# Sine attention: a filter with one ScalarE pass less, turned weights copied and rounded on ScalarE, and a new order of the two streams

## The reference, cut to the layer that changes

The program is a patch embedding and four pairs of attention and feed-forward layers on 8 sequences of 164 tokens and 64 features. The change acts in the fourth attention, the sine attention: scores are damped by a factor that depends on an integer remainder, go through a softmax, and the softmax weights are multiplied by a function made of a sine, an exponential and a cosine.

## Time and profile before

| | before |
|---|---|
| timed runs, median (lowest to highest) | 1230.77 us (1229.37 to 1239.6) |
| profiled execution | 1225.17 us |
| span in its trace | 1223.4 us |
| PE busy | 881.5 us (72%) |
| DVE busy | 834.6 us (68%) |
| ACT busy | 496.6 us (41%) |
| POOL busy | 158.1 us (13%) |
| chain that ended last: PE, DVE, ACT, issue | 43%, 29%, 8%, 6% |

### The profile page before, as it was taken

One profiled execution on the slowest core, in us unless ns is written; L12 is line 12 of the kernel. 1 busy time (PEld: TensorE's weight loads), 2 busy tenths in 40 slices (PEclk: granted clock), 3 DMA queues, 4 the chain that ended last, 5 costly groups with the idle time before them and its releaser, 6 DMA issues.

```text
span 1223.4 us, 18489 instructions
## 1 busy us (share of the span) xinstructions
PE 881.5 (72%) x6776; PEld 566.4 (46%) x6776; DVE 834.6 (68%) x1866; ACT 496.6 (41%) x1061; POOL 158.1 (13%) x182
## 2 busy tenths in 40 slices
PE   3676776858877887796848878888845577546587
PEld 2233344343646564573634654233524454345465
DVE  8875775536757724836755565656998779988755
ACT  1642652112130153153414212223895548964433
POOL 1440541010001010012314200000000000000000
PEclk7896895859987987987959787979775557855588
DMA  7000000000000000000000000000000000000000
GB/s 229 3 1 1 1 0 1 1 1 0 2 1 1 2 3 1 2 2 1 1 0 1 2 2 1 1 1 1 1 1 1 1 1 1 1 1 1 1 7 6
DMA packets 3003, 8.59 MB, mean 7 GB/s; under 512 B 1593, under 2 KB 1593, under 8 KB 2721
## 3 DMA queue, kind: packets, MB, share of 16 engines
q1 hardware_dynamic: 2914, 7.41, 2.0%
HBM read 7.08 MB, written 0.34 MB: 6 GB/s over the span
## 4 chain that ended last, share of the span: by engine, by line
PE 43%; DVE 29%; ACT 8%; issue 6%; POOL 2%; DVEq 0%; ACTq 0%; POOLq 0%
PE banks L2869 3%; PE banks L2682 3%; PE banks L1148 3%; PE banks L2697 2%; DVE ffn_maxima L1845 2%; PE banks L1905 2%; PE banks L1267 2%; PE banks L1626 2%; DVE attn_damp L3178 1%; DVE attn_peak L3130 1%; PE banks L2056 1%; PE banks L1781 1%; DVE attn_e L3122 1%; PE banks L2883 1%; PE banks L1796 1%
## 5 line engine op out<-in xcount | busy, mean ns | idle before, releaser
L587 POOL TENSOR_TENSOR sums<-sums,neg_half 82x4 f32<-82x4 f32 x44 | 47.9, 1101 | 654.1 <-DVE sums L544 654.1
L2869 PE MATMUL banks<-attn_diag,attn_e 82*82 82x82 f32 x512 | 64.6, 302 | 34.9 <-DVE attn_diag L3140 19.2
L2883 PE MATMUL banks<-attn_frac,attn_vals 82*64 82x82 f32 x512 | 42.5, 349 | 59.0 <-DVE attn_frac L3183 59.0
L2869 PEld LDWEIGHTS banks<-attn_diag,attn_e 82*82 82x82 f32 x512 | 59.1, 213 | 50.0 <-issue 26.2
L2883 PEld LDWEIGHTS banks<-attn_frac,attn_vals 82*64 82x64 f32 x512 | 35.9, 224 | 66.4 <-DVE attn_frac L3183 33.2
L707 POOL TENSOR_TENSOR mamba_drive<-mamba_spread_b,mamba_dtx 128x328 f32<-128x328 f32 x64 | 56.5, 887 | 72.1 <-DVE mamba_dtx L967 38.1
L986 DVE TENSOR_TENSOR_SCAN mamba_state<-banks,mamba_drive 128x328 f32<-128x328 f32 x64 | 53.4, 834 | 13.7 <-ACT banks L869 8.1
L3288 ACT ACT_TABLE_LOAD x27 | 34.6, 1283 | 53.7 <-PE banks L796 18.6
L770 PE MATMUL banks<-mamba_prod,p_embed 128*128 128x328 f32 x128 | 50.4, 480 | 4.1 <-DVE mamba_y L977 3.6
L2998 ACT ACTIVATE attn_e<-attn_e,attn_peak 82x164 f32<-82x164 f32 x128 | 53.3, 418 | 0.1
L2906 PE MATMUL banks<-attn_kf,attn_qf 64*82 64x164 f32 x256 | 33.3, 393 | 25.5 <-DVE attn_e L3122 24.5
(11 more groups left out here) (422 smaller groups left out, 2358.8 us busy)
## 6 DMA issues: line engine op xcount, KB each, us to landing
p_rest<-p_rest_dram SPq DMA_DIRECT2D x1, 2476.0 KB
low<-p_low_rest_dram SPq DMA_DIRECT2D x1, 1524.5 KB
patches<-p_patches_dram SPq DMA_DIRECT2D x3, 288.0 KB, 3.9
p_pairs<-p_pairs_dram SPq DMA_DIRECT2D x1, 514.0 KB
p_scan<-p_scan_dram SPq DMA_DIRECT2D x1, 419.5 KB
p_narrow_rest<-p_narrow_rest_dram SPq DMA_DIRECT2D x1, 381.0 KB
h<-p_text_dram SPq DMA_DIRECT2D x2, 164.0 KB
out_dram<-h SPq DMA_DIRECT2D x4, 82.0 KB
```

The source lines that it names most:

```text
L587: pool.tensor_tensor(sums, sums, half, ALU.pow).then_inc(rstd_ready, 1)
L2869: last = pe.matmul(ps[SCALED + par][0:TP, (2 * c + t) * TP:(2 * c + t + 1) * TP], e[:, i, par, c, t * TP:(t + 1) * TP], diag[:, j % 2, 2 * ...
L2883: last = pe.matmul(ps[OTHER + tile % 2][par * D:(par + 1) * D, 0:TP], vals[:, 2 * (tile // 2) + t, hd * D:(hd + 1) * D], frac[:, j % STEPS ...
```

```diff
@@ -167,7 +167,7 @@
     w.A = sb("A", [DI, NST])
     w.bias3 = sb("bias3", [3, 2, 8 * D], BF16)
     w.ones3 = sb("ones3", [3, 128], BF16)
-    w.half_pi, w.minus_half = sb("half_pi", [TP, 1]), sb("minus_half", [TP, 1])
+    w.half_pi, w.magic = sb("half_pi", [TP, 1]), sb("magic", [TP, 1])
     w.streams = [Stream(nc, w, s) for s in range(PASSES)]
     w.begun = nc.alloc_semaphore("begun")
...
@@ -696,8 +696,8 @@
         if layer.fresh:
             pool.wait_ge(rstd_ready, GROUPS)
             pool.memset(xi_pad[:, :, :, 0:DCONV - 1], 0.0).then_inc(zero_ready, 1)
-            yield
             pool.wait_ge(zero_ready, 1)
+            yield
         for q in range(Q):
             g = q // QG
             pool.wait_ge(dtx_ready, g + 1)
...
@@ -2801,20 +2801,37 @@
     v_step = Steps(sem("v_step"))
     var_ready, rstd_ready, xn_ready, turned, xT_ready = sem("var", "rstd", "xn_ready", "turned", "xT_ready")
     q_ps, q_ready, k_ps, k_ready, v_ps, v_ready = sem("q_ps", "q_ready", "k_ps", "k_ready", "v_ps", "v_ready")
-    s_ps, mag_ready, third_ready, floor_ready, kept_ready, filtered, peak_ready = sem(
-        "s_ps", "mag_ready", "third_ready", "floor_ready", "kept_ready", "filtered", "peak_ready")
-    exp_ready, recip_ready, diag_ready, z_ps, z_ready, turns_ready, rest_ready, square_ready, damp_ready = sem(
-        "exp_ready", "recip_ready", "diag_ready", "z_ps", "z_ready", "turns_ready", "rest_ready", "square_ready",
+    s_ps, mag_ready, floor_ready, kept_ready, filtered, peak_ready = sem(
+        "s_ps", "mag_ready", "floor_ready", "kept_ready", "filtered", "peak_ready")
+    exp_ready, recip_ready, diag_ready, z_ps, z_act, z_dve, turns_ready, rest_ready, sq_act, sq_dve, damp_ready = sem(
+        "exp_ready", "recip_ready", "diag_ready", "z_ps", "z_act", "z_dve", "turns_ready", "rest_ready", "sq_act", "sq_dve",
         "damp_ready")
     sin_ready, cos_ready, prod_ready, sum_ready, a_ready, used, o_read = sem(
         "sin_ready", "cos_ready", "prod_ready", "sum_ready", "a_ready", "used", "o_read")
     oT_ready, out_ps = sem("oT_ready", "out_ps")
     ps = w.psum
     SCALED, OTHER = 4, 6
+    OTHER_SCALED = 2
 
     def scores_of(j):
         b = 2 * (j % 2)
         return w.banks[0:TP, b:b + 2, 0:2 * SEQ].rearrange("p a (c n) -> p a c n", c=2)
+
+    def scaled_bank(j):
+        return OTHER_SCALED if j >= STEPS and j % 2 else SCALED
+
+    def scaled(j):
+        return w.banks[0:TP, scaled_bank(j):scaled_bank(j) + 2, 0:4 * TP]
+
+    def act_copies(j):
+        return j < STEPS or j % 4 == 0
+
+    def act_squares(j):
+        return j % STEPS >= STEPS // 2
+
+    def wait_z(engine, j):
+        by_act = len([i for i in range(j + 1) if act_copies(i)])
+        engine.wait_ge(z_act if act_copies(j) else z_dve, by_act if act_copies(j) else j + 1 - by_act)
 
     def q_bank(i):
         return 6 if i >= 4 else 4 if i % 2 else 2
@@ -2861,12 +2878,15 @@
         def turn_scaled(j):
             i = j % STEPS
             pe.wait_ge(diag_ready, j + 1)
-            if j:
-                pe.wait_ge(z_ready, j)
+            if 1 <= j <= STEPS:
+                wait_z(pe, j - 1)
+                pe.wait_ge(turns_ready, j)
+            elif j >= STEPS + 2:
+                wait_z(pe, j - 2)
             for par in range(2):
                 for c in range(2):
                     for t in range(2):
-                        last = pe.matmul(ps[SCALED + par][0:TP, (2 * c + t) * TP:(2 * c + t + 1) * TP],
+                        last = pe.matmul(ps[scaled_bank(j) + par][0:TP, (2 * c + t) * TP:(2 * c + t + 1) * TP],
                                          e[:, i, par, c, t * TP:(t + 1) * TP], diag[:, j % 2, 2 * par + c, :],
                                          start=True, stop=True)
             last.then_inc(z_ps, 1)
@@ -2909,12 +2929,15 @@
             last.then_inc(s_ps, 1)
 
         for i in range(4):
+            if i == 3:
+                pe.wait_ge(q_ready, 2)
+                pe.wait_ge(k_ready, 2)
+                scores(0)
+                yield
             queries_keys(i)
             yield
         pe.wait_ge(q_ready, 4)
         pe.wait_ge(k_ready, 4)
-        scores(0)
-        yield
         for t in range(STEPS + 2):
             if t + 1 == STEPS:
                 pe.wait_ge(q_ready, 4 * GROUPS)
@@ -2926,21 +2949,20 @@
             if 2 <= t < 6:
                 queries_keys(2 + t)
                 yield
-            elif t >= 6:
-                for i in (2 * (t - 6), 2 * (t - 6) + 1):
-                    values(i)
-                    yield
             if t >= 2:
                 turn_scaled(t - 2)
                 yield
-        for j in range(STEPS + 3, ALL - 2):
+        for j in range(STEPS + 3, STEPS + 5):
             scores(j)
+            yield
+        for i in range(NT):
+            if i % 2 == 0 and STEPS + 5 + i // 2 < ALL:
+                scores(STEPS + 5 + i // 2)
+                yield
+            values(i)
             yield
         pe.wait_ge(v_ready, NT)
         for i in range(STEPS):
-            if i < 2:
-                scores(ALL - 2 + i)
-                yield
             weigh(i)
             yield
         for i in range(STEPS):
@@ -2977,17 +2999,25 @@
             act.wait_ge(s_ps, j + 1)
             if j >= 2:
                 act.wait_ge(kept_ready, j - 1)
-            act.activation(mag[:, j % 2, :, :, :], scores_of(j), ACT.Abs, scale=1618.0).then_inc(mag_ready, 1)
-
-        def thirds(j):
-            act.wait_ge(mag_ready, j + 1)
-            act.activation(flat(mag, j % 2), flat(mag, j % 2), ACT.Identity, scale=1.0 / 3.0,
-                           bias=w.minus_half[:, 0:1]).then_inc(third_ready, 1)
+            act.activation(mag[:, j % 2, :, :, :], scores_of(j), ACT.Abs, scale=1618.0 / 3.0).then_inc(mag_ready, 1)
+
+        def copy_scaled(j):
+            act.wait_ge(z_ps, j + 1)
+            if j >= STEPS:
+                act.wait_ge(a_ready, j - STEPS + 1)
+            act.activation(z[:, j % STEPS, :, :, :].rearrange("p a c n -> p a (c n)"), scaled(j),
+                           ACT.Copy).then_inc(z_act, 1)
+
+        def whole_turns(j):
+            act.wait_ge(z_ps, j + 1)
+            act.activation(frac[:, j, :, :, :].rearrange("p a c n -> p a (c n)"), scaled(j), ACT.Identity,
+                           bias=w.magic[:, 0:1]).then_inc(turns_ready, 1)
 
         def square(j):
-            i = j % STEPS
-            act.wait_ge(z_ready, j + 1)
-            act.activation(flat(damp, i), flat(z, i), ACT.Square).then_inc(square_ready, 1)
+            wait_z(act, j)
+            if j >= STEPS:
+                act.wait_ge(a_ready, j - STEPS + 1)
+            act.activation(flat(damp, j % STEPS), flat(z, j % STEPS), ACT.Square).then_inc(sq_act, 1)
 
         def exponentials(j):
             i = j % STEPS
@@ -3001,7 +3031,13 @@
 
         def damping(j):
             i = j % STEPS
-            act.wait_ge(square_ready, j + 1)
+            if j < STEPS:
+                act.wait_ge(sq_act, j + 1)
+            elif act_squares(j):
+                square(j)
+                act.wait_ge(sq_act, STEPS + j % STEPS - STEPS // 2 + 1)
+            else:
+                act.wait_ge(sq_dve, j - STEPS + 1)
             w.tables.use(act, "exp_and_others", "natural_log_exp_and_others")
             act.activation(flat(damp, i), flat(damp, i), ACT.Exp, scale=-1.0 / (TURN * TURN * PHI)
                            ).then_inc(damp_ready, 1)
@@ -3010,7 +3046,7 @@
             i = j % STEPS
             act.wait_ge(rest_ready, j + 1)
             w.tables.use(act, "trig_and_small")
-            act.activation(flat(frac, i), flat(frac, i), ACT.Sin, scale=BELOW_2PI).then_inc(sin_ready, 1)
+            act.activation(flat(frac, i), flat(frac, i), ACT.Sin, scale=-BELOW_2PI).then_inc(sin_ready, 1)
 
         def cosines(j):
             i = j % STEPS
@@ -3024,57 +3060,63 @@
             act.wait_ge(used, 2 * tile + 2)
             act.activation(oT[:, tile, :], ps[OTHER + tile % 2][:, 0:TP], ACT.Copy).then_inc(oT_ready, 1)
 
+        def first_damping(j):
+            square(j)
+            damping(j)
+
         for i in range(4):
+            if i == 3:
+                size(0)
+                yield
             keys(i)
             yield
-        size(0)
-        yield
-        thirds(0)
-        yield
         for t in range(STEPS + 5):
+            if 3 <= t < STEPS + 3:
+                copy_scaled(t - 3)
+                yield
+                whole_turns(t - 3)
+                yield
             if 1 <= t <= STEPS:
                 exponentials(t - 1)
                 yield
             if t + 1 < STEPS + 5:
                 size(t + 1)
                 yield
-                thirds(t + 1)
+            if t > STEPS:
+                first_damping(t - STEPS - 1)
                 yield
             if 2 <= t < 6:
                 keys(2 + t)
                 yield
-            elif 6 <= t < 10:
-                for i in (2 * (t - 6), 2 * (t - 6) + 1):
```

(108 more changed lines are left out.)

## The result

The kernel after took 1178.53 us in the median of four runs (1168.09 to 1188.86), against 1230.07 us (1222.16 to 1239.6) for the kernel before on the same occasions. The ratio is 0.955 with a 95% interval of 0.9444 to 0.9655. The profiled execution took 1176.9 us, its span is 1175.1 us. The forecast was 28 us less; it became 52. The ratios and intervals of this document leave out executions more than 1.5% above the fastest of their kernel, and those of three experiments go by other runs of the kernel before than the medians printed beside them, so they are not the quotients of those medians.

A forecast was written before the change was run, and what follows sets the result against it. It took VectorE and ScalarE together to bound the sine attention; 13 us saved per pass, 26 in both, plus 2 from the new order, took 1230.8 us less 28 to about 1203, range 1186 to 1219.

The forecast's parts named there:

- the new order I count as 2 us of gain, with some 10 us either way, since no row shows what it does: Rest of the program outside the sine attention: its new order was counted as 2 us of gain, some 10 either way.
- The first half of a pass: Sine attention, first half with its products: 87.3 us expected to become about 81, neither VectorE nor ScalarE filling it alone.
- the 705 to 841 that were assumed: First half: ScalarE's sixteen added PSUM reads, priced at 705 to 841 ns each, 11.3 to 13.5 us in all.
- the wait for the dampings: First half: sines wait until all first dampings are done, so neither VectorE nor ScalarE can fill the stretch alone.
- The second half: Sine attention, second half: eight steps save about 8 us by overlapping turning and copying; a longer lag gives 1 back.
- About 3.1 us a step: Second half: reachable step time, against a turning every 4.08 us before, held by ScalarE's exponentials and VectorE together.
- the two copies that the forecast counted: Second half: VectorE's 25.21 us of busy time were to lose two copies and gain little.
- the next turning wait for VectorE's copy: Second half: the next turning needs the same banks, so turnings start every 4.08 us though products take 2.54.
- 13 forecast: Sine attention of one stream: both halves together were to save 13 us in a pass.
- 26 forecast: Sine attention of both streams: 13 us saved in each pass, 26 us in both.

## Why the prediction was wrong

**The main cause.** The time fell by 52 us, and not by 28, because the new order of the layers ahead of the sine attention won about as much in the trace as the changed layer itself. The sine attention went from 313.2 to 289.1 us for both streams (with the changed layer alone it took 288.6). The new order, with the same work in those layers, gained 18 us up to attn1, the second attention, and 15 to 26 us in the four layers behind attn1, some of which a lower clock in attn1 took back. In both stretches it is idle time of TensorE that went: up to attn1 94 to 95 us in the three traces with the old order and 70 to 72 in the four with the new one, in the four later layers 90 to 94 us in five traces and 73 to 79 in four. With the sine attention changed alone the kernel took 0.9732 of the time (0.9654 to 0.9809), about 33 us less; with the order alone 0.9853 (0.9775 to 0.9932), about 18 us less; the product is 0.959, and both together measured 0.955.

**The step that failed: "the new order I count as 2 us of gain, with some 10 us either way, since no row shows what it does".** With the order alone changed it measured about 18 us (8 to 28). That no row showed it was not so. The waits of the kernel before had TensorE waiting 40.1 us at the layers' heads for rows that VectorE was normalising, in six waits, the longest 12.8 us, while the other stream had work that could have stood there. The 28.6 us of them that went were made by the order of the two streams' steps and not by the data; after the change 11.5 us are left. With the new order in the first three layers alone they were 19.8 us and attn1 started at 279.6 us in place of 296.2. With two groups of steps moved by hand, the last steps of one stream's mamba first and a later layer's head out of the way, attn1 started at 289.3 us: the waiting causes part of the early gain, shown by that move, and the finer mixing of the two mambas the rest, which is argued from what is left. In the four later layers the waits for normalised rows hold less of it: with their order alone the stage went from 454.0 to 439.3 us and these waits only from 9.2 to 6.4. All waits of the line that turns rows for TensorE, whatever rows it turns, fell there from 26.5 to 17.1 us, TensorE's idle time by 12.5. That is a reading of the trace; no run takes those waits away one by one.

**The first half of a pass** (the sine attention of one stream, of whose 16 steps this is the first 8)**, forecast 6 us shorter: it became about 2 shorter** (89.8 to 88.1 us). The loop over the steps went from 56.0 to 49.6 us, and ScalarE's copy and rounding cost 714 and 798 ns, inside the 705 to 841 that were assumed. What was mis-sized is the work that the change moved behind the loop. The chain that ended last, after the change, shows it (start us, us, what):

```profile
878.68 0.75 ACT attn_damp L3042
...
881.24 0.69 ACT attn_mag L3002
...
886.88 1.96 PE banks L2875 x4
889.48 1.28 ACT L3315
890.77 0.75 ACT attn_frac L3049
```

From 874 to 889 us ScalarE does dampings, sizes and values, and only then the table for the sines is loaded. The stretch behind the loop grew from 33.8 to 38.5 us. The prediction named the wait for the dampings but gave it no price. VectorE is a second reason that no run separates from it: its last filter steps now stand ahead of its products, and the last of them ended at 889.55 us, when the table load began:

```profile
888.72 0.83 DVE L3172 TENSOR_REDUCE attn_peak<-attn_e 82x4 f32<-82x656 f32 x1
```

**The second half, forecast 7 us shorter: it became 9.9 shorter** (34.1 to 24.2 us). About 3.1 us a step had been expected, held by ScalarE and VectorE; instead TensorE was busy 20.9 of 24.2 us, and its turnings followed one another in 2.3 to 2.5 us, at the lower of its two clocks (0.50 in all of it). ScalarE with 20.2 and VectorE with 19.6 us are close behind, and the last 10 us of the chain run over them. VectorE lost more than the two copies that the forecast counted (26.4 to 19.6 us), since four squares went to ScalarE as well. With one pair of banks put back the stretch took 32.0 us, so the second pair holds 7.8 of the 9.9 us. By the order of the program it would not have done so alone. The forecast had the next turning wait for VectorE's copy; in the trace before, the copy ended at 947.23 us and what released the turning was the next diagonal, which VectorE makes behind that copy:

```profile
946.39 0.84 DVE L3148 COPY attn_z<-banks 82x656 f32<-82x656 f32 x1 [0.59 <-PE banks L2869]
947.35 0.50 DVE L3140 SCALAR_TENSOR_TENSOR attn_diag<-p_embed,attn_total 82x328 f32<-82x328 f32 x1
947.90 2.53 PE L2869 MATMUL banks<-attn_diag,attn_e 82*82 82x82 f32 x16 [1.55 <-DVE attn_diag L3140]
```

The change also lets the diagonals run two steps ahead of the copies. No run has two pairs of banks with the diagonals in their old place; there each turning would still have to wait for its diagonal.

In the traces the two errors in the halves nearly cancel: 12 us in each pass were measured, 13 forecast, and the miss is the order. By the timed runs the sine attention alone gave about 33 us (24 to 43) against 26 forecast, so some of the miss may be there.

**What hid part of it.** In the traces attn1 took 94.0 us before and 113.1 after, with the same 720 products. TensorE's granted clock over that stretch was 0.85 before and 0.64 after. The slow form does not need the change: a run with the old order in attn1 and all ahead of it took 117.0 us there, one with the sine attention alone changed 106.7. Each stream's attn1 takes about 43 us at the higher clock or 54 at the lower (50 in one case). The trace before was a lucky one, the only one of nine with both streams at the higher clock. Where timed runs have like mean clocks, the sums agree better than the medians: the kernel before took 1225.2 us at 0.780, and with the sine attention alone changed 1197.3 at 0.781, 28 less; before 1235.0 at 0.768, with the order alone 1204.3 at 0.767, 31 less; before 1239.6 at 0.765, with both 1180.2 at 0.764, 59 less. A mean over a whole run is a coarse control (another execution of the kernel before took 1240.6 us at 0.768), so this supports the split and doesn't prove it.

**Still open.** With the new order in the first three layers, no execution out of 19 had a mean clock above 0.774; with the old order there, 10 out of 24 had 0.778 or more. In the traces attn1 had the lower clock in 7 of 8 streams with the new order and in 3 of 6 with the old one. The new order may make the slow attn1 likelier and so give back part of its gain. No run here holds the clock and changes the order alone.

## What to carry to other kernels

When a diff replaces the order of two interleaved streams, look in the trace before for waits of the busiest engine that only the order makes: the engine idle at one stream's head while the other stream has work ready. Their sum, here 40.1 us of which 28.6 went, is a row like any other and gives the size of what a better order can win. It is no bound: TensorE's idle time in the six layers ahead of the sine attention other than attn1 fell by 43 us, since waits for other rows went too. When a copy out of PSUM holds the next product back, a second pair of banks is worth the copy and its wait at each step (about 1 us of 4 here), provided that nothing else the product needs is made behind that copy. Work that is moved out of a loop has to be priced where it lands.

## What the runs showed of the hardware

In this kernel the same layer ran at either of TensorE's clocks, 2.4 or 1.2 GHz, from run to run and even from one stream to the other within a run: attn1's product of 82 by 82 by 65 took 257 ns in the mean where both streams had the higher clock, 298 to 307 where one had, and 344 to 349 where neither had, and the layer's time moved by some 10 us with each stream (94.0, 104.0 to 106.8, and 113.1 to 117.0 us). In the trace after the clock fell within attn1 while TensorE was busy, and it stayed there for 20 us and more (the columns are those of the table by stretch above):

```profile
290.00:300.00 10.00, 7.96 (x105) 6.53 (x104) 4.86 (x9) 2.28 (x5) 0.00 (x0) 0.85 0.01 2
300.00:310.00 10.00, 10.00 (x90) 9.74 (x90) 5.83 (x12) 0.00 (x0) 0.00 (x0) 0.50 0.01 2
310.00:320.00 10.00, 10.00 (x89) 9.67 (x88) 5.83 (x12) 0.00 (x0) 0.00 (x0) 0.50 0.00 0
```

The Trainium skill ("TensorE: Matmul & The Clock Gate", Part 1: The HAM clock gate) says that the slow clock is the default and that activity releases it. This stretch does not agree: by the profile, which models the ends of products, TensorE had no idle time from 300 to 320 us, and it kept the lower clock (0.50).

For ScalarE the PSUM source was not the dearer one. The rounding of a block of 82x656, read from PSUM with a bias tile, took 798 ns, where the pass from SBUF to SBUF with a bias tile that the change removed had taken 841. Without a bias tile the size and the copy, read from PSUM, took 706 and 714 ns, the squares and exponentials from SBUF to SBUF 739 to 749.
